# Order of GpSimd, VectorE and TensorE at the end of a scan: low parts behind the second norms

### Which function is being tuned?

```python
def rmsnorm(x, w):
    return x * jax.lax.rsqrt(jnp.mean(x * x, axis=-1, keepdims=True) + EPS) * w
...
res = hidden_states
h = rmsnorm(hidden_states, ln1_w)
h = res + mamba2(h, w_in, conv_w, conv_b, A_log, D, dt_bias, w_out)
res = h
h2 = rmsnorm(h, ln2_w)                       # the "second norm", tile by tile
mlp = silu(h2 @ gate_w.T) * (h2 @ up_w.T) @ down_w.T
return res + mlp
```

### What does the change do?

In the loop of GpSimd, the low part of the second gate/up chunk waits for the second norm of tile 6, and the low part of the sums of pair 0 stands behind the loop, with a wait for the second norm of tile 7. VectorE makes the sums of pair 2 behind the norm of tile 7. TensorE turns tile 7 ahead of `gate_up(1, 0, (0,))`, not behind it.

```diff
@@ gpsimd
                 if b == B:
+                    pool.wait_ge(hn2, B - 1)
                     lo_part(GU_CHUNK + 1, ringS[:, 1, 1, :], ringS[:, 1, 0, :])
-                    t_low(0)
+            pool.wait_ge(hn2, B)
+            t_low(0)
@@ tensor
             pe.wait_ge(h2_f32, HB)
             gate_up(0, 0, (1,))
+            turn_h2(B - 1)
             pe.wait_ge(w_lo, GU_CHUNK + 2)
             pe.wait_ge(h2_lo, HB + 1)
             pe.wait_ge(h2_f32, HB + 1)
             gate_up(1, 0, (0,))
-            turn_h2(B - 1)
             pe.wait_ge(h2_lo, B - 2)
             pe.wait_ge(h2_f32, B - 2)
             gate_up(1, 0, (1,))
@@ vector
                 if b == B + 1:
                     low_h2(B - 2)
-                    token_sums(2)
...
                     low_h2(B - 3)
                     v.wait_ge(t_f32, 1)
                     token_sums(1)
+            token_sums(HB - 2)
             low_h2(B - 1)
             token_sums(HB - 1)
```

### What did one profiled run look like?

How to read it: one execution, slowest core, us unless ns; L and a number is a source line. 1 busy time by engine, 2 the same in 40 slices (tenths; PEclk the granted TensorE clock), 3 DMA queues, 4 the chain that set the end, 5 groups by cost and what they waited for, 6 DMA issues and landing times.

```text
span 394.0 us, 5136 instructions
## 1 busy us (share of the span) xinstructions
PE 378.9 (96%) x1795; PEld 303.5 (77%) x1795; DVE 294.9 (75%) x514; ACT 190.2 (48%) x385; POOL 134.4 (34%) x121
## 2 busy tenths in 40 slices
PE   7999999999989999999999999999999999998994
PEld 3778787766767888888888888878788888896773
DVE  2599995289989767979797978695555856758487
ACT  5778456877774634242424334863324144142241
POOL 2504222855857422828374646920000000000000
PEclk8999999999999999999999999999999999999999
DMA  7901530110001043021111111441110102101002
GB/s 253 327 12 54 184 124 15 53 55 0 1 2 55 2 151 114 25 84 52 56 53 54 56 53 53 161 161 53 55 48 35 53 28 80 53 27 53 28 2 80
DMA packets 12978, 27.62 MB, mean 70 GB/s; under 512 B 1841, under 2 KB 2225, under 8 KB 12954
## 3 DMA queue, kind: packets, MB, share of 16 engines
q1 hardware_dynamic: 12090, 25.87, 19.7%
q10 hardware_dynamic: 864, 1.44, 1.0%
HBM read 25.20 MB, written 2.11 MB: 69 GB/s over the span
## 4 chain that ended last, share of the span: by engine, by line
PE 81%; DVE 11%; issue 2%; POOL 2%; ACT 1%; DMA 1%; SPq 0%; DVEq 0%; ACTq 0%; POOLq 0%
PE bank L648 24%; PE bank L650 23%; PE bank L649 23%; PE bank L900 2%; PE bank L911 2%; DMA rows<-x 1%; PE bank L710 1%; DVE tmp L1614 1%; DVE tmp L1801 1%; PE bank L687 1%; PE bank L719 1%; DVE station L1584 1%; DVE tmp L1609 1%; DVE sets_f L1598 1%; PE bank L916 1%
## 5 line engine op out<-in xcount | busy, mean ns | idle before, releaser
L648 PE MATMUL bank<-sets,station 128*128 128x512 f32 x392 | 158.9, 405 | 0.9 <-POOL station L508 0.9
L650 PE MATMUL bank<-sets,station 128*128 128x512 f32 x392 | 152.9, 390 | 0.0
L649 PE MATMUL bank<-sets,station 128*128 128x512 f32 x392 | 152.9, 390 | 0.0
L648 PEld LDWEIGHTS bank<-sets,station 128*128 128x128 f32 x392 | 73.7, 188 | 17.9 <-issue 2.5
L649 PEld LDWEIGHTS bank<-sets,station 128*128 128x128 f32 x392 | 73.8, 188 | 16.0 <-issue 2.2
L650 PEld LDWEIGHTS bank<-sets,station 128*128 128x128 f32 x392 | 73.6, 188 | 15.8
L606 POOL TENSOR_TENSOR big<-tmp,side_f 128x512 f32<-128x512 f32 x17 | 26.4, 1567 | 24.8 <-DVE side_f L1674 24.8
L1362 ACT ACTIVATE small<-small 128x1 f32<-128x1 f32 x24 | 7.1, 295 | 50.0 <-DVE small L1803 50.0
L508 POOL TENSOR_TENSOR station<-raw,station 128x1024 fp32r<-128x1024 f32 x7 | 16.7, 2391 | 40.1 <-ACT station L1053 40.1
L1674 DVE TENSOR_TENSOR side_f<-side_f,bank 128x512 f32<-128x512 f32 x36 | 24.6, 684 | 4.5 <-PE bank L650 4.2
L1522 DVE SCALAR_TENSOR_TENSOR big<-bank,cw,big 128x508 f32<-128x508 f32 (+2 forms) x36 | 26.2, 739 | 1.3 <-ACT big L1113 0.3
(11 more groups left out here) (206 smaller groups left out, 661.3 us busy)
## 6 DMA issues: line engine op xcount, KB each, us to landing
raw<-wstream SPq DMA_DIRECT2D x31, 512.0 KB, 3.7
rows<-x SPq DMA_DIRECT2D x8, 256.0 KB, 5.0
big<-ctxT SPq DMA_DIRECT2D x8, 256.0 KB, 2.6
big<-ctx SPq DMA_DIRECT2D x8, 256.0 KB, 3.0
out<-tmp ACTq DMA_DIRECT2D x5, 256.0 KB, 2.0
decays<-step_rows SPq DMA_DIRECT2D x4, 256.0 KB, 3.7
big<-step_rows SPq DMA_DIRECT2D x4, 256.0 KB, 5.4
out<-tmp SPq DMA_DIRECT2D x2, 256.0 KB, 2.1
```

Of the source, the lines that this page charges most:

```text
L648: pe.matmul(ps, a_hi, b_lo, start=first, stop=False)
L649: pe.matmul(ps, a_hi, b_hi, start=False, stop=False)
L650: return pe.matmul(ps, a_lo, b_hi, start=False, stop=last)
```

### What were the times without the change?

| | |
|---|---|
| Median of 3 runs | 395.52 us (395.28 to 396.03) |
| Profiled execution, its own time | 395.84 us |
| Its span in the trace | 394.0 us |
| PE busy | 378.9 us (96%) |
| DVE (VectorE) busy | 294.9 us (75%) |
| ACT (ScalarE) busy | 190.2 us (48%) |
| POOL (GpSimd) busy | 134.4 us (34%) |
| Chain that ended last | PE 81%, DVE 11%, issue 2%, POOL 2% |

### Faster or slower?

About level: a run takes 0.48% less time than it did.

| | before | after |
|---|---|---|
| Median of 20 runs each, taken together | 396.48 us | 395.4 us |
| Ratio, 95% interval | | 0.9952 [0.9937, 0.9967] |
| Profiled execution, its own time | 395.84 us | 394.04 us |
| Its span in the trace | 394.0 us | 392.2 us |
| Turn of tile 5 to the end of the span | 281.3 us | 279.4 us |

The change makes the kernel faster by 0.5% (0.3 to 0.6%), about 1.9 us. The two medians lie only 1.1 us apart because the runs of either kernel fall into two groups (before 395.3 to 396.1 and 396.8 to 397.5 us, with one at 399.0; after 393.3 to 394.3 and 395.4 to 395.6 us), and group against group the change gains 1.8 to 1.9 us.

A forecast was written before the change was run, and what follows sets the result against it. TensorE was taken to bound the kernel (96% busy). Tile 6 gives 1.95 us and tile 7 0.4 us, together 2.35 us, less 0.1 us for crowding on GpSimd: 393.3 us, range 392.4 to 395.0.

The forecast's parts named there:

- The bound: Whole kernel: TensorE bounds it (96% busy) and hardly waits from the first gate/up piece on, so savings reach the end.
- Tile 6, 1.95 us: Turn of tile 6: with GpSimd waiting, VectorE's norm ends at about 115.85, the turn starts at 115.95 instead of 117.91.
- Tile 7, 0.4 us: Turn of tile 7: norm ends at about 122.5, TensorE arrives at 121.9 and waits 0.55 us, formerly 0.85 to 1.0.
- The sum: Whole kernel: 1.95 + 0.4 = 2.35 us saved, 0.1 us taken off for crowding; 393.3 us predicted.
- The crowding behind tile 7: Behind 122.5: GpSimd's low parts and weight sums meet VectorE's sums of pairs 2 and 3; just met, 0.1 us off.

### Why was the prediction right, and where one term was not?

The main cause: the change makes the kernel about 1.9 us faster because the second norm of tile 6 on VectorE no longer stands beside GpSimd's low part of the second gate/up chunk, and because GpSimd's other wait, for the norm of tile 7, keeps that gain from being lost again at tile 7. The norm fell from 2.77 to 0.75 us, and the wait of TensorE at the turn of tile 6 (its transpose of the normed tile) from 1.90 us to none.

- **The bound.** The prediction said that TensorE bounds the kernel and that a wait saved ahead of the gate/up pieces reaches the end. So it was: from the turn of tile 5 to the end of the span it is 281.3 us before and 279.4 us after, and no new wait of TensorE appears behind the turn of tile 7.
- **Tile 6, 1.95 us.** Right. The turn followed the last matmul start ahead of it by 2.28 us before and by 0.24 us after: 2.04 us. That the stall goes by the GpSimd instruction is shown: with the low part made in two instructions, in the kernel before, the norm took 1.69 us, and in both cases it ended 0.55 us behind the end of the GpSimd instruction that had begun ahead of it. The Trainium skill, page "SBUF — State Buffer", section "SBUF: two separate sides", calls the port pair that the two engines share "an exclusive lock, not a bandwidth split", held for the whole instruction, and names a VectorE operation with two SBUF inputs among those that need it. The trace agrees: the norm (inputs `tmp` and `big`) stands 2.77 us beside GpSimd, while the low part of a tile, which has one input in PSUM (`bank`) and one in SBUF (`sets`), took 0.68 us beside GpSimd (from 117.78 us in the kernel before, with GpSimd at work from 117.27 to 120.12).
- **The second wait.** The prediction treated GpSimd's two waits as one. The first isn't enough: with it alone the norm of tile 6 also took 0.75 us, but GpSimd's low part of the sums of tiles 0 and 1 (pair 0) then held up another of VectorE's sums of tiles 2 and 3 (pair 1; 2.61 us), TensorE waited 3.25 us at tile 7, its clock was half for 6.8 us from within that wait on, and the kernel took 397.87 us (ratio 1.0048). The second wait alone was not run.
- **Tile 7, 0.4 us.** This is the term that failed. The prediction let the norm of tile 7 follow the end of GpSimd's residual at once, so that TensorE would wait 0.55 us. The residual ended 2.05 us behind the start of the sum, as forecast, but the norm started 0.47 us later still (121.86 to 122.33), where it was 0.10 us for tiles 5 and 6. TensorE waited 0.97 us, more than the 0.85 of before: minus 0.1 us instead of plus 0.4. Why those 0.47 us are there isn't shown (ScalarE's root mean square, the other value that the norm waits for, was done at 121.81); they were the same in the two traces of the change and in the two of its parts that have the same order on VectorE.
- **The sum.** 2.25 us were forecast, 1.9 measured. As a ratio, 393.3 to 395.52 us is 0.994, inside the measured [0.9937, 0.9967]. The median of 395.4 us itself lies 2.1 us above the predicted time and 0.4 us above the end of the range, 395.0. Of this 1.0 us is the kernel before, which had 396.48 us in the same comparison and not 395.52. The other 1.1 us would fit the start of the program, which took 1.4 us longer in some traces; that it did so in the eleven of the 20 runs that took about 395.5 us isn't shown. The range so holds for the difference between the kernels, not for the time as such.
- **The crowding behind tile 7.** The prediction saw GpSimd's low parts collide with the sums of pairs 2 and 3, called the low part of tile 7 just met, and took off 0.1 us. Of the eight sums of those pairs three took 2.5 to 2.6 us and three 0.84 to 0.96 us where 0.41 is their length alone, but nobody waited for the result: the low part of tile 7, which the prediction had due at about 128.2 us, ended at 128.3, and TensorE, held up at the turn, came for it only at 129.1. With the turn put back into its old place it did wait 0.27 us for it.
- **What it missed.** The two moves are not needed and cost 1.1 us. With GpSimd's two waits alone, and the sums of pair 2 and the turn of tile 7 where they were, the kernel took 392.7 us (ratio 0.9916 [0.9899, 0.9933]), and neither turn waited. Ahead of the norm of tile 7 the sums of pair 2 fill the 1.24 us in which VectorE otherwise waits, and put that norm only 0.8 us later; behind it, they collide with GpSimd's next low part (2.62 us for one of them) and hold up the low part of tile 7. And the turn of tile 7 put one piece (12 matmuls) sooner only comes sooner than its operand: with it put back alone, the wait of 0.97 us was gone and the kernel took 0.5 us less from the turn of tile 5 to the end. The two moves without GpSimd's waits gained nothing there (281.3 us, as before).

### What carries over to other kernels?

Where VectorE and GpSimd both read and write SBUF, look for a VectorE instruction of unusual length in the timeline and for the GpSimd instruction that began just ahead of it: if the short one is on the critical chain, let the long one wait for it, and check which later instructions then meet the moved one, since the stall moves with it. Take parts of a bundled change by themselves: here two waits gave 3.0 us and two reorderings beside them took back 1.1. Work that fills a gap ahead of a late operand can be nearly free, as the sums of pair 2 were here, and can become a cost once it is moved behind it.

### What did the runs show of the hardware?

- **At a wait of 1.92 us the clock fell.** In the kernel with the low part in halves, TensorE waited 1.92 us at the turn of tile 7 (at 127.79 us), and from about 128.4 to 131.8 us the granted clock was 1.2 instead of 2.4 GHz; in the kernel before, with waits of 1.90 and 0.85 us at the two turns, it stayed at full speed. The rows of the first, with the mean granted clock as the third number from the end:

```profile
127.00:130.00 3.00, 2.21 (x9) 1.83 (x10) 1.06 (x2) 1.51 (x3) 2.97 (x2) 0.74 0.00 0
130.00:133.00 3.00, 3.00 (x11) 2.41 (x10) 3.00 (x3) 0.52 (x1) 2.39 (x1) 0.70 0.00 0
```

  From the turn of tile 7 to the end of the span this trace took 1.6 us more than the one before, nearly as much as the change gains. With the wait of 3.25 us the clock was low for 6.8 us, and the same stretch took 2.7 us more. A wait saved can so be worth more than its length, in some executions; the length alone doesn't say in which, as 1.90 us kept the clock and 1.92 did not.
- **The start differs by 1.4 us between executions.** The turn of tile 5 came at 112.7 to 112.9 us in six traces and at 114.2 us in two, with the same program up to there. The difference is there in the first matmuls, which took longer. The small matmul of the first norm's weights, with both waits alone (turn of tile 5 at 112.77):

```profile
5.30 1.12 PE L771 MATMUL bank<-tmp,ones 1*128 1x512 f32 x2
```

  and with the turn put back (114.21):

```profile
5.63 2.07 PE L771 MATMUL bank<-tmp,ones 1*128 1x512 f32 x2
```

  The granted clock in the record doesn't tell this: its mean over the first 12 us is 1.00 in the two traces with the longer start and 0.86 to 0.88 in the six others. Differences of 1 us between kernels are therefore better read from a common event in the trace than from a few medians.
